# A chunked state-space pass between two graph layers: order of TensorE's work in a block's first chunk, and in the seam

## The chip, the cores and the metric

The kernel runs on one core of one Trainium2 chip. The metric is device time in microseconds: the median of three timed runs, beside which one further execution was taken with the hardware profiler.

Five engines run their own instruction streams, each in order, and meet at semaphores: TensorE (PE; PEld is its weight load), VectorE (DVE), ScalarE (ACT), GpSimd (POOL) and SyncE (SP, which issues the large transfers).

## What is computed

`x` is 4096 x 128, `adj` is 4096 x 4096, all float32. Four layers add to `x`, each on a layer-normalised copy:

```
x = x + L0_gnn(layernorm(x), adj, W, b)          # normalised adjacency times (x W^T + b)
x = x + L0_ffn(layernorm(x))                     # a Mamba-2 block, sequence of 4096 in chunks of 128
x = x + L1_gnn(layernorm(x), x2, adj, adj, ...)  # two adjacency products, two MLPs of 3 layers, merged
x = x + L1_ffn(layernorm(x))                     # 8 experts of 3 layers, soft gates
```

The part that the change touches is in the Mamba-2 block. Per chunk of 128 rows and head `h` (4 heads of 64):

```
A_cum        = cumsum(dt * A)                                   # within the chunk
Lmat[l, s]   = exp(A_cum[l] - A_cum[s])  for s <= l             # "decay"
Y_diag       = (C B^T * Lmat) (x * dt)
states       = B^T (exp(A_cum[last] - A_cum) * x * dt)          # exp(...) is "dece"
Y_off        = (C * exp(A_cum)) state_before                    # C * exp(A_cum) is "grown"
state        = exp(A_cum[last]) * state_before + states
Y            = (Y_diag + Y_off + D x) * silu(z)                 # then RMS norm and projections
```

## The kernel before, in words

**Three passes.** The adjacency matrix streams through the core three times, in 8 blocks of 512 rows (`NB`), each of 16 strips (`G`) of 512 KB. A strip is two column groups of 128; its float32 values are split into two float16 halves, and TensorE makes six products of 128x512 from it (three for each column group), all into the bank `acc_ps`. Pass 0 multiplies it with `x2` and sums its rows; pass 1 is the first graph layer's product; pass 2 is the second graph layer's product with `x`. `KINDS` says for each strip of a pass whether it comes as float32 and is split on the way (V: ScalarE makes the high half at L328, VectorE the low half at L336) or comes back already split from DRAM (H). In pass 1 the kinds are `VVVVHHVVHHHHVVHH`, in pass 2 all strips are H.

**The second pass (pass 1) also carries the Mamba-2 block.** `iter1(b, ...)` multiplies the strips of block `b` and, between them, works off the chunks of the block before, `a = b - 1`. Blocks are called here by the chunks that they work off: block 1 is `iter1(1)`, blocks 2 to 6 are a loop, block 7 is `iter1(7)` and the **seam**, block 8, is `iter1(8)`. The seam has no strips of pass 1 left; it takes the first strips of pass 2 in their place.

**TensorE's order is written out by hand.** `fill(lo, hi)` puts the strips at places `lo` to `hi - 1` there. In the seam, the table `LATE` maps a place to the strip that it takes; a place mapped to `G` takes none, and strips 14 and 15 follow after the pass, because they need the last rows of `x` (`feat`, VectorE L1429). After the places 9 to 11 come the chunks:

- `chunk_scores(a, c)` makes four things for chunk `c`. First the **transposes** of `xs` and `B` into bank b4 (L560, L561), which wait for the last activations of the convolution (`act`, ScalarE L1051). Then the **score rows**: the log decays of all heads into bank b5 (`barred`, `unpick`, and four products `pick` of 128x128). Then **B times C** into b2 (`wide`), which waits for `m` (VectorE has used the former one), `dec` and `dece` (ScalarE L1059), since b2 also held the sums that these two read. Last the **growth factors** into b7 (four products `pick` of 64 columns), which wait for `ec` and `zs`.
- `chunk_outputs(a, c)` makes the chunk's **outputs** (`decay`, `union`, 8 records) and states (`union`, `xt`), and adds the former state's part (`grown`, `state`). It waits for `y` and `st` of the chunk before.
- `chunk_project` and `chunk_squares` project the finished rows.

**The other engines in a chunk.** ScalarE, in this order: `xt` (L1065) copies the transposes, `decay` (L1068) is the exponential of the score rows, for chunk 0 a copy of C (L1072), `grown` (L1074) is the exponential of the growth factors; after chunk 0 the high half of the next block's first V strip. Ahead of chunk 0 stand a table load, `dend` and `dece` (L1058, L1059). VectorE, in this order: `decay` times B times C (L1524), `grown` times C (L1527), `y` (L1535), the state update (L1542); after chunk 0's products the low half of that same strip.

```
fill(9, 12)
if before:
    chunk_scores(a, 0)
fill(12, 13)
if before:
    chunk_scores(a, 1)
    chunk_outputs(a, 0)
```

Of the kernel before, what the change touches and what calls it, by code (L numbers as in the profile page):

```python
# [14 lines left out]
P = 128  # L15
# [5 lines left out]
G = NT // GJ  # L21
SLOTS = 8
NBUF = 4
DI, DS, NH, HD = 256, 64, 4, 64
# [9 lines left out]
SPLIT_HI, SPLIT_LO = (0, 3, 4, 5), (0, 4, 5, 6)  # L34
EXPERT_FRONT = (2, 2, 2)
EXPERT_FILL = (0, 1, 1, 0, 1, 0, 1, 1, 0, 1, 0, 0)
LATE = {12: G, 13: 12, 14: 13}
LEAD = 4
NBUF0, LEAD0 = 8, 6
SPLITS = [sum(k == "V" for k in kinds) for kinds in KINDS]  # L40
# [34 lines left out]
def wait(eng, sem, value):  # L75

    if isinstance(value, int) and value <= 0:
        return
    eng.wait_ge(sem, value)


def build(nc, x_in, x2_in, adj_in, par_in, out):
    with ExitStack() as ctx:
        def sb(name, shape):
            return ctx.enter_context(nc.sbuf_tensor(name, shape, F32))

        def sbt(name, shape, dtype):
            return ctx.enter_context(nc.sbuf_tensor(name, shape, dtype))

        def bank(name):  # L90
            return ctx.enter_context(nc.psum_tensor(name, [P, BT], F32))

        def sem(name):
            return ctx.enter_context(nc.semaphore(name))
# [44 lines left out]
        zs = wide[:, 0:2]  # L139
        xs = [wide[:, 2 + k] for k in range(2)]  # L140
        bs, bs_full = wide[0:DS, 4], wide[:, 4]
        cs, cs_twice = wide[0:DS, 5], wide[:, 5]
# [8 lines left out]
        rows = sbt("rows", [P, P], BF16)  # L151
        pick = sbt("pick", [P, CH], BF16)
# [4 lines left out]
        dec = sb("dec", [P, CH])  # L157
        dece = sb("dece", [P, 3, CH])
# [19 lines left out]
        def pc(name, lo=0, hi=None, rows=P):  # L178
            a, b = COL[name]
            return par[0:rows, a + lo:(a + hi if hi is not None else b)]  # L180
# [29 lines left out]
        b2, b3, b4, b5, b6, b7 = (bank(f"b{i}_ps") for i in range(2, 8))  # L210
# [37 lines left out]
        p1 = {n: sem("p1_" + n) for n in names1}  # L248
# [148 lines left out]
        def _(pe):  # L397
            def mm(o, l, r, start=True, stop=True, **k):
                return nc.tensor.matmul(o, l, r, start=start, stop=stop, **k)  # L399

            def adjacency(ph, b, lo, hi, halved, free_sem):

                for q in range(lo, hi):
                    if q == 0:
                        wait(pe, free_sem, b)
                    split = KINDS[ph][q] == "V"
                    if split:
                        wait(pe, lo_done, counted(ph, b, q, "V"))
                        hi_lo = buffer(ph, q)
                    else:  # L410
                        wait(pe, adj_loaded[q % SLOTS], strip_loaded(ph, b, q))
                        hi_lo = ring16[:, q % SLOTS]
                    for j in range(GJ):
                        i = q * GJ + j
                        mm(acc_ps[:], halved[:, i, 0, :], hi_lo[:, 0, j, :], start=i == 0, stop=False)
                        mm(acc_ps[:], halved[:, i, 0, :], hi_lo[:, 1, j, :], start=False, stop=False)
                        ins = mm(acc_ps[:], halved[:, i, 1, :], hi_lo[:, 0, j, :], start=False, stop=i == NT - 1)
                    ins.then_inc(split_used if split else adj_used, 1)
# [106 lines left out]
            for k in range(2):  # L525
                ins = mm(b6[:, k * P:(k + 1) * P], pc("w_out_t", k * P, (k + 1) * P), pc("w_lin"))
# [21 lines left out]
            pe.wait_ge(prep_pool, 8)  # L548
            mm(b6[:, 0:2 * CH], pc("ones", rows=NH), head_in[:].rearrange("p k c h -> p (k c h)")).then_inc(prep_pe, 1)

            def chunk_scores(a, c):
                n = C * a + c

                wait(pe, p1["act"], 4 * a + 4)
                wait(pe, p1["xT"], n)
                if c == 0:
                    wait(pe, p1["xbc"], 3 * a + 3)
                cc = slice(c * P, (c + 1) * P)
                for k in range(2):
                    nc.tensor.transpose(b4[:, k * P:(k + 1) * P], xs[k][:, cc], ident)  # L560
                nc.tensor.transpose(b4[:, DI:DI + P], bs_full[:, cc], ident).then_inc(p1["xT_ps"], 1)  # L561


                wait(pe, p1["ee"], n)
                wait(pe, p1["rows"], 3 * a + 3)
                hc = slice(c * NH, (c + 1) * NH)
                mm(b5[:].rearrange("p (h l) -> p h l", h=NH), ident16[:], barred[:].unsqueeze(1).broadcast_to([P, NH, P]),
                   stop=False, skip_group_check=True)
                mm(b5[:].rearrange("p (h l) -> p h l", h=NH), rows[:], unpick[:, hc].unsqueeze(2).broadcast_to([P, NH, P]),
                   start=False, stop=False, skip_group_check=True)  # L570
                for h in range(NH):
                    ins = mm(b5[:, h * P:(h + 1) * P], pick[:, c * NH + h:c * NH + h + 1].broadcast_to([P, P]), rows[:],
                             start=False, stop=(h == NH - 1), skip_group_check=True)
                ins.then_inc(p1["rb_ps"], 1)

                wait(pe, p1["m"], n)
                wait(pe, p1["dec"], a + 1)
                wait(pe, p1["dece"], 3 * a + 3)
                if c == 0:
                    mm(b2[:, 0:P], bs[:, cc], cs[:, cc]).then_inc(p1["gt_ps"], 1)  # L580
                else:
                    wait(pe, p1["c_twice"], a + 1)
                    mm(b2[:, 0:P], bs_full[:, cc], cs_twice[:, cc]).then_inc(p1["gt_ps"], 1)

                wait(pe, p1["ec"], n)
                wait(pe, p1["zs"], 2 * a + 2)
                for k in range(2):
                    for e in range(2):
                        h = c * NH + 2 * k + e
                        ins = mm(b7[DS * e:DS * (e + 1), k * P:(k + 1) * P], pick[:, h:h + 1].broadcast_to([P, HD]), rows[:],  # L590
                                 tile_position=(0, DS * e))
                ins.then_inc(p1["ec_ps"], 1)

            def chunk_outputs(a, c):
                n = C * a + c
# [27 lines left out]
            def chunk_project(b, a, c):  # L623
                n = C * a + c
                i = c % 2
                wait(pe, p1["y2"], n + 1)
                wait(pe, p1["x2"], n - 1)
                if c % 2:
                    wait(pe, p1["m"], C * b)
                bk = (tr_ps, b2)[c % 2]  # L630
                for k in range(2):
                    ins = mm(bk[:, 0:D], y2[i][:, k * P:(k + 1) * P], w_ol[:, k, :], start=(k == 0), stop=(k == 1))
                ins.then_inc(p1["o_ps"], 1)

            def chunk_squares(b, a, c):
                n = C * a + c
                i = c % 2
                wait(pe, p1["ssq"], n + 1)
                bk = (tr_ps, b2)[c % 2]
                for k in range(2):  # L640
                    ins = mm(bk[:, D:D + 1], y[i][:, k * P:(k + 1) * P], pc("ones", 0, 1),
                             start=(k == 0), stop=(k == 1))
                ins.then_inc(p1["ss_ps"], 1)

            def iter1(b, here, before):
                a = b - 1
                seam = isinstance(b, int) and b == NB

                def fill(lo, hi):

                    if here:
                        adjacency(1, b, lo, hi, sup16, p1["z_sb"])
                    elif seam:
                        for at in range(lo, hi):
                            q = LATE.get(at, at)
                            if q < G - 2:
                                pe.wait_ge(p1["flo"], q // 2 + 1)
                                adjacency(2, 0, q, q + 1, feat16, None)
# [14 lines left out]
                if before:  # L673
                    wait(pe, p1["xt_sb"], b)
                    wait(pe, p1["ee"], C * a)
                    for c in range(C):
                        ins = mm(b5[:, c * NH:(c + 1) * NH], xhat_t[:, c * P:(c + 1) * P],
                                 pc("w_in", 2 * DI + 2 * DS, 2 * DI + 2 * DS + NH))
# [30 lines left out]
                    nc.tensor.transpose(b5[0:CH, P:2 * P], acum, ident).then_inc(p1["rowT_ps"], 1)  # L709
                fill(9, 12)  # L710
                if before:
                    chunk_scores(a, 0)
                fill(12, 13)
                if before:
                    chunk_scores(a, 1)
                    chunk_outputs(a, 0)
                    chunk_scores(a, 2)
                    chunk_outputs(a, 1)
                    chunk_project(b, a, 0)
                    chunk_squares(b, a, 0)  # L720
                    chunk_scores(a, 3)
                    chunk_outputs(a, 2)
                    chunk_project(b, a, 1)
                    chunk_squares(b, a, 1)
                    chunk_outputs(a, 3)
# [11 lines left out]

            pe.wait_ge(w_split, 6)
            iter1(1, True, True)
            with pe.Fori(2, NB) as b:  # L740
                iter1(b, True, True)
            iter1(NB, False, True)


# [1191 lines left out]
```

## Time and profile before

| | before |
|---|---|
| median of three runs | 1009.94 us (1008.3 to 1010.64) |
| the profiled execution | 1007.13 us, its span 1005.5 us |
| PE busy | 944.0 us (94%) |
| DVE busy | 717.7 us (71%) |
| ACT busy | 605.5 us (60%) |
| POOL busy | 256.1 us (25%) |
| mean granted TensorE clock | 0.990 |

The span runs from the first to the last instruction. Matmul records are pipelined: a record may begin before the one ahead of it ends, and their ends are modelled, so starts are the surer numbers. In a timeline, a row with x8 is eight records in sequence, and the bracket at its end says how long the engine stood idle before it, and who released it. A float32 product counts as two records.

### The profile page before, as it was taken

The page shows a single profiled execution, that of the slowest core. Times are in us where ns is not written, and L with a number is a line of the kernel's source. Part 1 is how long each engine was busy: PE and PEld are TensorE (multiplying, and loading weights), DVE is VectorE, ACT ScalarE, POOL GpSimd, SP SyncE. Part 2 cuts the span into 40 slices and gives each one's busy share as a digit, 9 for nine tenths or more (in the row PEclk, how much of TensorE's full clock was granted, in tenths as well). Part 3 has the DMA queues.
Part 4 walks back from the last instruction along what each step waited for, and adds up shares of the span by engine and source line. Part 5 has one row for each costly group of instructions (what it writes and reads, how often), then busy time and mean ns, then how long its engine had stood idle before and what let it go on. Part 6 is the DMA issues. An engine that isn't in the chain of part 4 may idle for free.

```text
span 1005.5 us, 20350 instructions
## 1 busy us (share of the span) xinstructions
PE 944.0 (94%) x6134; PEld 510.4 (51%) x6134; DVE 717.7 (71%) x1747; ACT 605.5 (60%) x917; POOL 256.1 (25%) x299
## 2 busy tenths in 40 slices
PE   3989999999987899999999999989999999999987
PEld 1334444444443556465665646545555555555455
DVE  4878898888567587978788796766574656647366
ACT  4666777767534756657485662626483754838366
POOL 0324444345120325152442514230101001010100
PEclk9989999999999899999999999999999999999998
DMA  9999999999799686959687695746657475574400
GB/s 368 414 417 418 418 419 414 402 402 415 256 417 395 237 317 214 349 204 376 235 310 302 230 348 192 265 146 211 212 176 258 146 243 180 197 248 144 161 1 22
DMA packets 75562, 278.56 MB, mean 277 GB/s; under 512 B 8448, under 2 KB 8448, under 8 KB 75136
## 3 DMA queue, kind: packets, MB, share of 16 engines
q1 hardware_dynamic: 74304, 270.57, 72.4%
q10 hardware_dynamic: 576, 5.38, 1.3%
q0 software_dynamic: 640, 2.10, 0.5%
q8 instruction: 21, 0.34, 0.1%
q14 instruction: 21, 0.17, 0.0%
HBM read 208.80 MB, written 69.21 MB: 276 GB/s over the span
## 4 chain that ended last, share of the span: by engine, by line
PE 52%; ACT 14%; issue 13%; DMA 8%; DVE 7%; POOL 4%; SPq 1%; POOLq 0%; ACTq 0%; DVEq 0%
PE acc_ps L399 32%; PE b_ps L399 16%; DMA ring<-adj_dram 7%; ACT wide L1130 3%; ACT union L1128 3%; DVE x L1655 2%; ACT union L1139 1%; PE tr_ps L399 1%; DVE halves L336 1%; POOL union L1808 1%; ACT halves L328 1%; POOL y L1826 1%; ACT wide L1141 1%; POOL x L1818 1%; ACT L1040 1%
## 5 line engine op out<-in xcount | busy, mean ns | idle before, releaser
L336 DVE TENSOR_TENSOR halves<-ring,halves 128x1024 f16<-128x1024 f32 x128 | 157.9, 1256 | 41.2 <-ACT halves L328 40.8
L399 PE MATMUL acc_ps<-ring,feat 128*128 128x512 f16 x768 | 181.7, 379 | 3.7 <-DVE feat L1429 2.8
L328 ACT ACTIVATE halves<-ring 128x1024 f16<-128x1024 f32 x128 | 131.6, 1050 | 64.8 <-DMA ring<-adj_dram 38.0
L399 PEld LDWEIGHTS acc_ps<-ring,feat 128*128 128x128 f16 x768 | 73.2, 99 | 87.6 <-issue 13.5
L399 PE MATMUL acc_ps<-halves,feat 128*128 128x512 f16 x384 | 93.1, 394 | 16.6 <-DVE halves L336 16.0
L399 PE MATMUL acc_ps<-halves,sup 128*128 128x512 f16 x384 | 91.0, 383 | 3.4 <-DVE halves L336 3.2
L336 DVE TENSOR_TENSOR union<-ring,union 128x1024 f16<-128x1024 f32 x64 | 79.5, 1257 | 15.7 <-ACT union L328 15.6
L399 PE MATMUL acc_ps<-ring,sup 128*128 128x512 f16 x384 | 89.0, 379 | 0.0
L399 PE MATMUL acc_ps<-union,feat 128*128 128x512 f16 x384 | 88.3, 379 | 0.3 <-DVE union L336 0.3
L262 POOL TENSOR_TENSOR spare<-neg_half 128x1 f32<-128x1 f32 x40 | 55.0, 1376 | 124.0 <-DVE deg L1296 79.9
L399 PE MATMUL b_ps<-xt,par 128*128 128x512 f16 x288 | 75.0, 383 | 4.0 <-ACT wide L1130 2.5
L328 ACT ACTIVATE union<-ring 128x1024 f16<-128x1024 f32 x64 | 65.1, 1050 | 18.9 <-DMA ring<-adj_dram 15.5
L1720 POOL TENSOR_TENSOR rstd<-var,neg_half 128x4 f32<-128x4 f32 x24 | 26.2, 1093 | 194.2 <-DVE var L1185 194.2
L1655 DVE SCALAR_TENSOR_TENSOR x<-b_ps,gate,x 128x128 f32 (+1 forms) x256 | 71.5, 343 | 1.0 <-PE b_ps L399 0.6
L1626 DVE TENSOR_TENSOR union<-wide,union 128x512 f16<-128x512 f32 x64 | 44.3, 692 | 38.9 <-ACT wide L1130 38.4
L399 PEld LDWEIGHTS acc_ps<-halves,feat 128*128 128x128 f16 x384 | 37.4, 101 | 65.5 <-issue 24.6
L1856 POOL DMA_DIRECT2D out_dram<-x x8 | 5.0, 622 | 220.9 <-DVE x L1655 220.9
L399 PEld LDWEIGHTS acc_ps<-halves,sup 128*128 128x128 f16 x384 | 36.4, 98 | 47.0 <-DVE halves L336 4.6
L1128 ACT ACTIVATE union<-b_ps,bn_f,bn_s 128x512 f16<-128x512 f32 x64 | 51.8, 810 | 12.3 <-PE b_ps L399 12.1
L399 PEld LDWEIGHTS acc_ps<-union,feat 128*128 128x128 f16 x384 | 36.8, 98 | 44.0 <-issue 4.1
L399 PEld LDWEIGHTS acc_ps<-ring,sup 128*128 128x128 f16 x384 | 38.0, 101 | 38.9
L1808 POOL TENSOR_TENSOR union<-xt,cols 128x256 f32<-128x256 f32 x32 | 23.3, 729 | 119.1 <-ACT xt L1065 119.1
(234 smaller groups left out, 1752.0 us busy)
## 6 DMA issues: line engine op xcount, KB each, us to landing
ring<-adj_dram SPq DMA_DIRECT2D x192, 512.0 KB, 9.0
ring<-saved_halves SPq DMA_DIRECT2D x192, 512.0 KB, 4.9
saved_halves<-halves SPq DMA_DIRECT2D x96, 512.0 KB, 7.3
saved_halves<-union SPq DMA_DIRECT2D x32, 512.0 KB, 9.3
side<-x_dram SPq DMA_DIRECT2D x4, 512.0 KB, 6.6
out_dram<-x POOLq DMA_DIRECT2D x8, 256.0 KB, 3.8
x<-x_dram ACTq DMA_DIRECT2D x1, 1792.0 KB, 15.4
par<-par_dram ACTq DMA_DIRECT2D x1, 1666.5 KB, 10.2
```

The costliest lines, as they stand in the source:

```text
L262: engine.tensor_tensor(o, neg_half[:, 0:1], neg_half[:, 1:2], ALU.add)
L328: nc.scalar.activation(buffer(ph, q)[:, 0], ring[:, q % SLOTS], ACT.Copy).then_inc(hi_done, 1)
L336: dve.tensor_tensor(buffer(ph, q)[:, 1], ring[:, q % SLOTS], buffer(ph, q)[:, 0], ALU.subtract).then_inc(lo_done, 1)
L399: return nc.tensor.matmul(o, l, r, start=start, stop=stop, **k)
L1040: A(zs[:, k], bk[:], ACT.Silu).then_inc(p1["zs"], 1)
L1128: A(h16[e % 3][:, 0], src, ACT.Relu, scale=bn_s[:, e:e + 1], bias=bn_f[:, e:e + 1]).then_inc(p2["h1_hi"], 1)
L1130: A(h1[e % 2][:], src, ACT.Relu, scale=bn_s[:, e:e + 1], bias=bn_f[:, e:e + 1]).then_inc(p2["h1"], 1)
L1139: A(h2_16[k % 3][:, 0], src, ACT.Relu, scale=bn_s[:, E + k:E + k + 1], bias=bn_f[:, E + k:E + k + 1]).then_inc(p2["h2_hi"], 1)
L1626: V.tensor_tensor(h16[e % 3][:, 1], h1[e % 2][:], h16[e % 3][:, 0], ALU.subtract).then_inc(p2["h1_lo"], 1)
L1655: V.scalar_tensor_tensor(out=x[:, t0 + c, :], in0=(b2, b7)[e % 2][:, c * D:(c + 1) * D], scalar=gate[:, c, e:e + 1], in1=x[:, t0 + c, :], ...
L1720: Q.tensor_tensor(rstd[:], var[:], neg_half[:, 0:C], ALU.pow).then_inc(ln_rstd, 1)
L1808: Q.tensor_tensor(h3(xdt[i][:]), h3(xt[i][:, 0:DI]), cols[:, 1, c, :].unsqueeze(2).broadcast_to([P, NH, HD]), ALU.mult).then_inc(p1["xdt"], 1)
```

## The change

In `chunk_scores` the last two parts become functions. For chunks 1 to 3 their order stays: B times C, then the growth factors. For chunk 0 it is now the growth factors, then what is handed in as `between` (the strip at place 12), then B times C. In the seam, `LATE` takes strip 11 out of place 11, puts it at place 13 where strip 12 was, and strip 12 at place 14, ahead of strip 13, at the end of the iteration.

```
-LATE = {12: G, 13: 12, 14: 13}
+LATE = {11: G, 12: G, 13: 11, 14: 12, 15: 13}
...
-            def chunk_scores(a, c):
+            def chunk_scores(a, c, between=None):
...
-                wait(pe, p1["m"], n)
-                wait(pe, p1["dec"], a + 1)
-                wait(pe, p1["dece"], 3 * a + 3)
+                def scores():
+
+                    wait(pe, p1["m"], n)
+                    wait(pe, p1["dec"], a + 1)
+                    wait(pe, p1["dece"], 3 * a + 3)
+                    if c == 0:
+                        mm(b2[:, 0:P], bs[:, cc], cs[:, cc]).then_inc(p1["gt_ps"], 1)
+                    else:
+                        wait(pe, p1["c_twice"], a + 1)
+                        mm(b2[:, 0:P], bs_full[:, cc], cs_twice[:, cc]).then_inc(p1["gt_ps"], 1)
+
+                def growth():
+
+                    wait(pe, p1["ec"], n)
+                    wait(pe, p1["zs"], 2 * a + 2)
...
                 if c == 0:
-                    mm(b2[:, 0:P], bs[:, cc], cs[:, cc]).then_inc(p1["gt_ps"], 1)
+                    growth()
+                    between()
+                    scores()
                 else:
...
+                    scores()
+                    growth()
...
                 fill(9, 12)
                 if before:
-                    chunk_scores(a, 0)
-                fill(12, 13)
-                if before:
+                    chunk_scores(a, 0, lambda: fill(12, 13))
                     chunk_scores(a, 1)
```

TensorE in block 1, at chunk 0 (the loop of blocks 2 to 6 and block 7 read alike). The row `wide` into `b2_ps` is B times C, `pick` of 64x128 are the growth factors, `acc_ps` is strip 12, and the last two are chunk 1's transposes:

```order
 L399 MATMUL b5_ps<-unpick,rows 128x512
 L399 MATMUL b5_ps<-rows,pick 128x128 x4
-L399 MATMUL b2_ps<-wide 128x128
-L399 MATMUL b7_ps<-rows,pick 64x128 x4
-L399 MATMUL acc_ps<-halves,sup 128x512 x6
+L399 MATMUL b7_ps<-rows,pick 64x128 x4
+L399 MATMUL acc_ps<-halves,sup 128x512 x6
+L399 MATMUL b2_ps<-wide 128x128
 L560 MATMUL b4_ps<-par,wide 128x128 x2
 L561 MATMUL b4_ps<-par,wide 128x128
```

B times C moved behind strip 12; the growth factors and the strip each moved one place ahead.

TensorE in the seam, around chunk 0. `acc_ps` of x18 are strips 9 to 11, of x12 strips 9 and 10:

```order
-L399 MATMUL acc_ps<-ring,feat 128x512 x18
-L560 MATMUL b4_ps<-par,wide 128x128 x2
-L561 MATMUL b4_ps<-par,wide 128x128
-L399 MATMUL b5_ps<-barred,ident16 128x512
-L399 MATMUL b5_ps<-unpick,rows 128x512
-L399 MATMUL b5_ps<-rows,pick 128x128 x4
-L399 MATMUL b2_ps<-wide 128x128
-L399 MATMUL b7_ps<-rows,pick 64x128 x4
```

```order
+L399 MATMUL acc_ps<-ring,feat 128x512 x12
+L560 MATMUL b4_ps<-par,wide 128x128 x2
+L561 MATMUL b4_ps<-par,wide 128x128
+L399 MATMUL b5_ps<-barred,ident16 128x512
+L399 MATMUL b5_ps<-unpick,rows 128x512
+L399 MATMUL b5_ps<-rows,pick 128x128 x4
+L399 MATMUL b7_ps<-rows,pick 64x128 x4
+L399 MATMUL b2_ps<-wide 128x128
```

Strip 11 (six products) left the place ahead of the transposes, and the growth factors and B times C changed places with nothing between them. The streams of the other engines and of SP are the same.

## Rows read from the trace of the kernel before

**Rows 1.** The page, busy time of an engine, share of the span, instructions.

```profile
PE 944.0 (94%) x6134; PEld 510.4 (51%) x6134; DVE 717.7 (71%) x1747; ACT 605.5 (60%) x917; POOL 256.1 (25%) x299
```

**Rows 2.** Who TensorE waited for, 300 to 715 us: total, times, longest.

```profile
PE b_ps L399 <- ACT dece L1059: 5.2, 7, 0.7
```

**Rows 3.** Timeline of TensorE, block 2: start us, us, engine, line, operation, idle before.

```profile
380.29 0.43 PE L560 MATMUL b_ps<-par,wide 128*128 128x128 f32 x2 [1.18 <-ACT wide L1051]
...
381.10 0.39 PE L399 MATMUL b_ps<-rows,pick 128*128 128x128 bf16 x4
382.23 0.46 PE L399 MATMUL b_ps<-wide 64*128 64x128 f32 x2 [0.74 <-ACT dece L1059]
382.61 0.30 PE L399 MATMUL b_ps<-rows,pick 128*64 128x128 bf16 x4
382.85 1.47 PE L399 MATMUL acc_ps<-halves,sup 128*128 128x512 f16 x6
384.15 0.38 PE L560 MATMUL b_ps<-par,wide 128*128 128x128 f32 x2
...
384.91 0.39 PE L399 MATMUL b_ps<-rows,pick 128*128 128x128 bf16 x4
385.13 0.44 PE L399 MATMUL b_ps<-wide 128*128 128x128 f32 x2
...
388.52 0.61 PE L399 MATMUL b_ps<-decay,union 128*64 128x128 f32 x8
...
394.84 0.66 PE L399 MATMUL b_ps<-decay,union 128*64 128x128 f32 x8 [0.16 <-issue]
```

**Rows 4.** Timeline of ScalarE, block 2.

```profile
380.18 1.28 ACT L1058 ACT_TABLE_LOAD   x1
...
383.71 0.38 ACT L1074 ACTIVATE grown<-b_ps 128x256 f32<-128x256 f32 x1
383.99 1.05 ACT L328 ACTIVATE halves<-ring 128x1024 f16<-128x1024 f32 x1
```

**Rows 5.** Timeline of VectorE, block 2.

```profile
383.06 0.69 DVE L1524 TENSOR_TENSOR decay<-decay,b_ps 128x512 f32<-128x512 f32 x1 [1.08 <-ACT decay L1068]
384.12 0.43 DVE L1527 TENSOR_TENSOR grown<-grown,wide 128x256 f32<-128x256 f32 x1 [0.37 <-ACT grown L1074]
385.07 1.23 DVE L336 TENSOR_TENSOR halves<-ring,halves 128x1024 f16<-128x1024 f32 x1 [0.52 <-ACT halves L328]
...
387.71 0.47 DVE L1542 SCALAR_TENSOR_TENSOR state<-state,dend,b_ps 128x64 f32<-128x64 f32 x2
...
394.27 0.47 DVE L1542 SCALAR_TENSOR_TENSOR state<-state,dend,b_ps 128x64 f32<-128x64 f32 x2
```

**Rows 6.** Timelines of VectorE and TensorE, block 7, chunks 0 and 1.

```profile
603.57 0.67 DVE L1524 TENSOR_TENSOR decay<-decay,b_ps 128x512 f32<-128x512 f32 x1
...
604.77 0.44 PE L399 MATMUL b_ps<-wide 128*128 128x128 f32 x2
```

**Rows 7.** Timelines of TensorE, ScalarE and VectorE, seam.

```profile
639.50 4.05 PE L399 MATMUL acc_ps<-ring,feat 128*128 128x512 f16 x18
643.38 0.38 PE L560 MATMUL b_ps<-par,wide 128*128 128x128 f32 x2
...
665.87 1.47 PE L399 MATMUL acc_ps<-ring,feat 128*128 128x512 f16 x6 [2.26 <-DVE feat L1429]
...
641.88 1.33 ACT L1051 ACTIVATE wide<-union,par 128x512 f32<-128x512 f32 x2
...
647.17 0.43 DVE L1527 TENSOR_TENSOR grown<-grown,wide 128x256 f32<-128x256 f32 x1 [0.37 <-ACT grown L1074]
```

**Rows 8.** Busy time by stretch, blocks 1 and 2 (PEclk third from last); TensorE in block 1.

```profile
333.00:339.80 6.80, 6.75 (x25) 3.68 (x26) 2.34 (x3) 4.87 (x10) 1.23 (x2) 0.50 0.68 266
378.00:383.00 5.00, 3.08 (x22) 1.62 (x20) 3.89 (x8) 4.85 (x10) 0.30 (x1) 1.00 0.96 255
...
333.05 0.69 PE L560 MATMUL b_ps<-par,wide 128*128 128x128 f32 x2 [2.40 <-ACT wide L1051]
```

More of the change, by code:

```diff
@@ L574, in chunk_scores @@
                 ins.then_inc(p1["rb_ps"], 1)
-                wait(pe, p1["m"], n)
-                wait(pe, p1["dec"], a + 1)
-                wait(pe, p1["dece"], 3 * a + 3)
+                def scores():
[10 more added lines that the diff above has]
+                    wait(pe, p1["zs"], 2 * a + 2)
+                    for k in range(2):
+                        for e in range(2):
+                            h = c * NH + 2 * k + e
+                            ins = mm(b7[DS * e:DS * (e + 1), k * P:(k + 1) * P], pick[:, h:h + 1].broadcast_to([P, HD]), rows[:],
+                                     tile_position=(0, DS * e))
+                    ins.then_inc(p1["ec_ps"], 1)
                 if c == 0:
-                    mm(b2[:, 0:P], bs[:, cc], cs[:, cc]).then_inc(p1["gt_ps"], 1)
-                else:
[L582 to L592, printed above, removed]
+                    growth()
+                    between()
+                    scores()
+                else:
+                    scores()
+                    growth()
             def chunk_outputs(a, c):
```

## The prediction

> **What bounds the kernel now.** I read the page first: TensorE is busy for 94% of the span [rows 1], so a microsecond counts where TensorE stands still or where its next work is held. Then the list of who waited for whom on TensorE, over the second pass (300 to 715 us): the largest entry is the one that the change aims at, B times C waiting for `dece` of ScalarE, 7 times 0.74 us, 5.2 us in all [rows 2]. There are eight blocks of rows in this pass, so one of them, the first, has no such wait. Then the timelines of the three engines around one block. I take the second block; the distances used below stand alike in blocks 2 to 6, five times.
>
> I count from T = 380.29, the start of chunk 0's transposes [rows 3]. On TensorE the score rows follow, then B times C at 382.23, then the growth factors, strip 12 at 382.85, and chunk 1's transposes at 384.15. The reader is to see that from there TensorE works without a gap up to the outputs of chunk 3, which start at 394.84 after 0.16 us of waiting. ScalarE at the same time runs in one row from the table load at 380.18 to the end of the growth exponential, 383.71 + 0.38 = 384.09, and goes on with the first strip of the next block, which ends at 383.99 + 1.05 = 385.04 [rows 4]. VectorE waits 0.52 us for just that strip (its subtraction starts at 385.07), and after it runs without a gap to the end of chunk 0's state update, 387.71 + 0.47 = 388.18 [rows 5]. So two chains run side by side from T: one on TensorE, and one of ScalarE and VectorE that TensorE does not feed in this stretch. They meet at the outputs of chunk 1, which wait for `y` and `st` of chunk 0. TensorE starts them at 388.52, only 0.34 after the state update's end. That small distance decides the forecast.
>
> **The change part by part.**
>
> *The swap in chunk 0 of blocks 2 to 6.* In chunk 1, where nothing waits, B times C starts 385.13 - 384.91 = 0.22 after the last score-row group [rows 3]. So in chunk 0 TensorE was ready for it at 381.10 + 0.22 = 381.32, and lost 382.23 - 381.32 = 0.91 us (the 0.74 is counted from a modelled end). Now the growth factors start at 381.32. They need the previous block's exponential and gates, both old. Strip 12 follows 0.24 later (382.85 - 382.61) at 381.56, then 1.30 later (384.15 - 382.85) B times C at 382.86, past the old start 382.23 that `dece` had set, so without a wait. Its row lasts 0.46 to 383.32, and 0.38 after its start chunk 1's transposes begin, at 383.24 in place of 384.15. The wait is gone and TensorE is 0.91 ahead.
>
> What is late next? VectorE's product with the decay tile now waits for B times C and moves from 383.06 to about 383.35, ending at 384.05. B times C of chunk 1 needs that bank and is ready at 385.13 - 0.91 = 384.22: met, barely. The product with the growth tile starts at 384.12 as before, since ScalarE's exponential ends at 384.09 either way. The strip's subtraction starts at 385.07 as before, because ScalarE delivers its half at 385.04 either way. Hence the state update still ends at 388.18. The outputs of chunk 1 could start at 388.52 - 0.91 = 387.61, but wait for it. From one such wait in the trace, state update ending at 394.27 + 0.47 = 394.74 and outputs of chunk 3 starting at 394.84 [rows 3, 5], the way costs 0.10: start at 388.28. The gain is 0.24. After a wait the first product of that group takes 0.66, without one 0.61, so 0.05 goes back. I take **0.2 us per block**, with bounds 0.15 and 0.30 (no restart cost and 0.04 of way). What follows in the block is fed by these outputs, so it keeps the lead. Five blocks: 1.0 us (0.75 to 1.5).
>
> *Block 7.* The third pass has no strip to split, so ScalarE and VectorE have no strip here. VectorE is late for another reason: its product with the decay tile ran only at 603.57 to 604.24, after other work of its own [rows 6]. B times C of chunk 1, at 604.77 so far, then starts at 604.24 + 0.10 = 604.34. Gain 0.43, less 0.05: **0.4** (0.3 to 0.5).
>
> *Block 1.* No wait on `dece` there, so **0** (0 to 0.1).
>
> *The seam (block 8).* Three strips ran in 643.38 - 639.50 = 3.88 ahead of T, 1.29 each [rows 7]. With strip 11 gone TensorE is ready at 642.09, but the second activation that T needs ends at 641.88 + 1.33 = 643.21. T moves by about 0.1, and 1.2 us of idle time stands in place of the strip. From T on ScalarE's row again decides: VectorE's product with the growth tile waited 0.37 for it, ended at 647.60, and the outputs of chunk 0 need it. Nothing ahead of it in that row is touched. At the end, strips 12 and 13 now run where strip 13 ran alone, before strip 14, for which TensorE waited 2.26 us for VectorE's `feat` [rows 7]. That covers another 1.30. Without that cover the strip would cost 1.30. SP's order is the same. Its reloads of the slots of strips 11 and 12 go out later, and are first read after strip 15. The seam gives **0.05** (-0.1 to 0.1).
>
> *Sum.* 1.0 + 0.4 + 0 + 0.05 = 1.45, bounds 0.95 to 2.2. The profiled execution took 1007.13 us with a span of 1005.5, and would take 1005.7. It is 2.8 below the median of the three timed runs, 1009.94, to which I carry the same difference: **1008.5 us**, 0.14% less. About 0.2%, 2.0 us, is what a measurement of this kernel can tell from no change (its three runs lie between 1008.3 and 1010.64), so the likeliest verdict is no difference, with the gain leaning to the fast side.
>
> **The rivals.**
>
> *A: all of the wait comes back.* 7 times 0.74 is 5.2 us: 1004.7. For it: TensorE shows no other idle time in these chunks. Against it: the state update's end, 0.34 ahead of the outputs of chunk 1, in a chain of ScalarE and VectorE that starts at T.
>
> *B, slower: TensorE's clock falls in the seam.* TensorE will stand idle 1.2 us ahead of T and again some 0.4 at B times C. In the first block it was idle for 2.40 us ahead of T, and then had a granted clock of 0.50 (1.2 GHz) for the 6.80 us from 333 [rows 8]. Half of that, 3.4, is lost work. If that happens in the seam, some 0.4 of it falls on the wait at B times C, and the sum is -1.45 + 3.0 = +1.55: 1011.5. It decides if the clock falls below 1.00 between 643 and 650. Against it: from 378 to 383, in the second block, TensorE was busy for only 3.08 of 5.00 us and kept 1.00 [rows 8]. The Trainium skill, "TensorE: Matmul & The Clock Gate", Part 1 (The HAM clock gate), says that the low clock is the state of rest and that activity releases it, which speaks against putting a gap where a strip stood. By that rule the seam would lose those 3.0 us, and the time would be 1011.5. The first block's rows agree with it, the second block's show that a gap of 1.18 us is not enough.
>
> *C: the change does not reach the end.* T of a block is set by a chain that begins with the load of a strip and ends with ScalarE's activations (T waited 1.18 us for them in the second block [rows 3]). I read that load as released by TensorE, so that it moves along. If instead the transfers keep their own pace, the lead of blocks 2 to 6 is eaten at the next T, and only block 7's 0.4 and the seam's 0.05 are left: 1009.5.
>
> **How the numbers follow.** My sum: 0.72, A: 0.08, B: 0.08, C: 0.12. Within my sum's case the line at 2.0 us lies 0.55 above the sum, inside both its bounds and the scatter of the runs, so I give 0.25 of the 0.72 to faster and 0.46 to no difference. With A all faster, C nearly all no difference, and B split between no difference and slower: faster 0.33, same 0.60, slower 0.07. The range: the largest sum, 2.2, below the lowest run, 1008.3, is 1006.1; the high end takes in C with the scatter above the median (0.7): 1010.2. I take 1006.0 to 1010.3. A and most of B stay out.
>
> **What would show it.** In the changed profile the waits of B times C on `dece` should be gone in blocks 2 to 7 (a short one may stay in the seam), and in blocks 2 to 6 a new wait of some 0.5 us should stand before the outputs of chunk 1, released by VectorE's state update, which should end 7.9 us after T as before. T should follow T some 0.2 us sooner in each of those blocks. Strip 14's wait for `feat` should shrink from 2.26 to about 1. I am wrong if the outputs of chunk 1 start earlier than 7.9 us after T (A), if the granted clock leaves 1.00 in the seam (B), or if the wait at T grows by what the chunks gained (C).

## The result, and the profile after

The changed kernel takes 1004.89 us in the median of 11 runs (1002.0 to 1007.22), the kernel before 1007.92 in as many beside it (1006.61 to 1010.64). The ratio is **0.9965, 95% interval 0.9952 to 0.9978**: 2.2 to 4.8 us less. The prediction had said 1008.5 and 1.45 us less. So two things missed. The base was one: the median of the three runs that were known, 1009.94, lies 2.0 above that of the eleven. The gain was the other: it is twice the forecast, and outside its bounds of 0.95 to 2.2.

The profiled execution took 1005.06 us, its span 1003.3. The page's row of busy times, for [rows 1]:

```profile
PE 947.4 (94%) x6134; PEld 510.7 (51%) x6134; DVE 715.7 (71%) x1747; ACT 605.4 (60%) x917; POOL 259.0 (26%) x299
```

Who TensorE waited for, 300 to 715 us: total, times, longest. It answers to [rows 2].

```profile
PE b_ps L560 <- ACT wide L1061: 5.0, 5, 1.6
...
PE b_ps L399 <- issue: 2.9, 15, 0.6
PE acc_ps L399 <- DVE feat L1439: 1.5, 2, 1.0
...
PE b_ps L399 <- ACT dece L1069: 0.6, 1, 0.6
```

Of the seven waits for `dece` one is left, in the seam, and "issue" has more entries than before: short ones ahead of outputs. (Lines are ten higher than before.) TensorE in block 2, which answers to [rows 3]; the last row is the next block's first transposes:

```profile
378.68 0.43 PE L560 MATMUL b_ps<-par,wide 128*128 128x128 f32 x2 [1.62 <-ACT wide L1061]
...
379.49 0.62 PE L399 MATMUL b_ps<-rows,pick 128*128 128x128 bf16 x8
380.04 1.47 PE L399 MATMUL acc_ps<-halves,sup 128*128 128x512 f16 x6
381.44 0.48 PE L399 MATMUL b_ps<-wide 64*128 64x128 f32 x2
381.86 0.44 PE L560 MATMUL b_ps<-par,wide 128*128 128x128 f32 x2
...
386.15 0.30 PE L399 MATMUL b_ps<-rows,pick 128*64 128x128 bf16 x4
386.62 0.66 PE L399 MATMUL b_ps<-decay,union 128*64 128x128 f32 x8 [0.17 <-issue]
...
393.00 0.66 PE L399 MATMUL b_ps<-decay,union 128*64 128x128 f32 x8 [0.16 <-issue]
...
400.45 0.54 PE L676 MATMUL b_ps<-par,z_t 128*128 128x128 f32 x3
```

VectorE in the same stretch, for [rows 5]:

```profile
382.04 0.69 DVE L1534 TENSOR_TENSOR decay<-decay,b_ps 128x512 f32<-128x512 f32 x1 [2.11 <-PE b_ps L399]
...
383.46 1.23 DVE L336 TENSOR_TENSOR halves<-ring,halves 128x1024 f16<-128x1024 f32 x1 [0.40 <-ACT halves L328]
...
386.05 0.47 DVE L1552 SCALAR_TENSOR_TENSOR state<-state,dend,b_ps 128x64 f32<-128x64 f32 x2
```

T is 378.68. Chunk 1's transposes follow at 3.18 (before 3.86), the outputs of chunk 1 at 7.94 (8.23) and those of chunk 3 at 14.32 (14.55). The state update ends at 386.52, 7.84 after T, and the outputs start 0.10 behind it. From T to the next block's first transposes it is 21.77 (before 402.29 - 380.29 = 22.00).

Block by block, from T to the next block's transposes, the two profiled executions differ by 2.55 in block 1 (24.39 to 21.84), by 0.24 in each of blocks 2 to 6, and by 0.44 in block 7. Against that the seam, from its T to the end, is 1.37 longer (362.08 to 363.45), and what lies between and ahead takes 0.68 longer. That makes the 2.14 between the spans. So the largest term by far in this pair is one that the prediction put at nothing, and in the seam there is a loss. In both the clock differs. The stretches behind T in block 1, and in the seam (granted clock third from last), for [rows 8]:

```profile
333.50:340.30 6.80, 6.75 (x61) 4.45 (x62) 3.39 (x6) 5.91 (x13) 2.67 (x4) 1.00 0.83 330
...
642.00:645.50 3.50, 3.50 (x21) 2.44 (x23) 1.35 (x3) 2.63 (x6) 2.45 (x4) 0.51 0.38 146
```

And TensorE in the seam, for [rows 7]: T, B times C, strip 14.

```profile
639.87 0.44 PE L560 MATMUL b_ps<-par,wide 128*128 128x128 f32 x2 [1.01 <-ACT wide L1061]
...
641.88 0.60 PE L399 MATMUL b_ps<-wide 64*128 64x128 f32 x2 [0.57 <-ACT dece L1069]
...
663.77 1.04 PE L399 MATMUL acc_ps<-ring,feat 128*128 128x512 f16 x4 [0.96 <-DVE feat L1439]
```

Block 1, at half clock before, is at full clock here. The seam is at half for 3.4 us from 642.05, just behind the wait at B times C.

### The profile page after: what moved, and what is told of

Read it like the earlier page. It is cut to its first block, busy times and chain, and to the rows that moved or that the text cites. A ratio compares the mean times of both kernels' runs of the same rounds, so it can differ in the third digit from the quotient of the medians.

```text
span 1003.3 us, 20350 instructions
## 1 busy us (share of the span) xinstructions
PE 947.4 (94%) x6134; PEld 510.7 (51%) x6134; DVE 715.7 (71%) x1747; ACT 605.4 (60%) x917; POOL 259.0 (26%) x299
## 4 chain that ended last, share of the span: by engine, by line
PE 53%; ACT 14%; issue 14%; DMA 8%; DVE 6%; POOL 4%; SPq 1%; POOLq 0%; ACTq 0%; DVEq 0%
PE acc_ps L399 33%; PE b_ps L399 17%; DMA ring<-adj_dram 7%; ACT wide L1140 3%; ACT union L1138 3%; DVE x L1665 2%; ACT union L1149 1%; PE tr_ps L399 1%; POOL union L1818 1%; ACT halves L328 1%; POOL y L1836 1%; ACT wide L1151 1%; POOL x L1828 1%; ACT L1050 1%; PE tr_ps L430 1%
```

## The experiments

In the quotes, theory 1 is the prediction's: two chains from T meet at the outputs of chunk 1, and VectorE's state update caps TensorE's lead. Theory 2 looks for the missing gain in the seam's new table. The first quotes each number a rival of their own as theory 3; the theory 3 of the later ones is another, and is told in its place. T to the next transposes is the distance from a block's T to the next block's first transposes. A ratio is against the kernel before on the same chip.

### Which part carries the gain

*The swap alone.*

```
-LATE = {11: G, 12: G, 13: 11, 14: 12, 15: 13}
+LATE = {12: G, 13: 12, 14: 13}
```

> The swap in chunk 0 as in the change, LATE as before: the seam keeps strip 11 ahead of its transposes. Theory 1 (the lead is cut off by the state update of chunk 0, and what the change gained beyond that is the place where TensorE's clock was low, which is another in each execution): in blocks 2 to 6 the outputs of chunk 1 start 7.94 us after T, those of chunk 3 14.32 after T (8.23 and 14.55 before), in block 7 the latter 14.1; sum 1.7 us, ratio 0.998. Theory 2 (moving strip 11 is worth more than I gave it, and makes up the rest of the measured 3 to 3.5 us): this kernel loses half of the change's gain, ratio 0.998 too, but in its trace the seam from T to the span's end is 1.5 to 2 us longer than in the changed kernel at the same clock. Theory 3 (the whole wait comes back in the end): ratio 0.995.

Measured: ratio 0.9968 (0.9955 to 0.9982). Outputs of chunk 1 at 7.93 in blocks 2 to 6, T to the next transposes 21.76, block 7 21.8.

*The table alone*, with the old order of chunk 0.

> Only LATE as in the change, chunk 0 in the old order. Theory 1: nothing within 0.5 us, ratio 1.000; TensorE stands idle some 1.1 us ahead of the seam's T and strip 14's wait shrinks from 2.26 to about 1. If the clock falls in the seam in its profiled execution, T to the outputs of chunk 1 takes about 8.4 us there in place of 7.0. Theory 2 (the seam makes up the rest): 1.5 to 2 us faster, ratio 0.998 to 0.9985.

Measured: 1.0003 (0.9986 to 1.0020). Outputs of chunk 1 at 8.23. In this execution too the clock fell in the seam (0.50 from 643.7). The swap carries the gain; theory 2 is out. Block 1, though in the old order, had the full clock here, and took 22.08, not 24.39.

### What caps the lead

*Growth factors first, but the strip behind B times C.*

```
                     growth()
-                    between()
                     scores()
+                    between()
```

> The full change, but in chunk 0 only the growth factors stand ahead of B times C, and strip 12 stays behind it. TensorE then waits for dece again, some 0.5 us, in blocks 2 to 7. Theory 1: the outputs of chunk 1 can start 8.23 - 0.24 = 7.99 us after T, just when the state update lets them, so blocks 2 to 6 gain the same 0.25 as with the whole change; only block 7 keeps 0.24 of its 0.44. Ratio to before within 0.0005 of the whole change's, and chunks 1.4 us shorter in all. Theory 3 (what counts is how much of the wait on dece is filled): a quarter of the change's gain, ratio 0.999.

Measured: 0.9978 (0.9964 to 0.9992). TensorE in its block 2, T at 378.72:

```profile
380.65 0.46 PE L399 MATMUL b_ps<-wide 64*128 64x128 f32 x2 [0.51 <-ACT dece L1069]
381.04 1.47 PE L399 MATMUL acc_ps<-halves,sup 128*128 128x512 f16 x6
...
386.72 0.50 PE L399 MATMUL b_ps<-decay,union 128*64 128x128 f32 x6
```

A wait of 0.51 is back, and the outputs of chunk 1 still start at 8.00, and those of chunk 3 at 14.32 as in the full change. In blocks 2 to 6 the strip's place is worth 0.06 at the one and nothing at the other. Only block 7 lost by it (22.02 in place of 21.8). The ratio itself was expected within 0.0005 of the full change's 0.9965 and lies 0.0013 from it; the two intervals overlap.

*The full change, and the next block's first V strip split later*, so that ScalarE and VectorE reach chunk 1 sooner.

```
-SPLIT_HI, SPLIT_LO = (0, 3, 4, 5), (0, 4, 5, 6)
+SPLIT_HI, SPLIT_LO = (2, 3, 4, 5), (3, 4, 5, 6)
```

> The full change, and the next block's first V strip is split later: its high half on ScalarE after chunk 2's products (step 2 in place of 0), its low half on VectorE after chunk 2's state update (step 3 in place of 0). Theory 1 (this strip is what holds VectorE's state update of chunk 0, and with it TensorE's lead): state update of chunk 0 ends some 6.7 us after T in place of 7.9, the outputs of chunk 1 start 7.5 after T and no longer wait, those of chunk 3 13.8 to 13.9; 0.45 us more per block in blocks 1 to 6, 2.5 to 3 us in all, ratio 0.993 to 0.994 to before. Theory 3 (the lead was already whole): no change against the changed kernel, ratio 0.9965.

Measured: 0.9942 (0.9923 to 0.9961), 1001.64 us in the median of six. Its block 2, TensorE:

```profile
379.05 0.43 PE L560 MATMUL b_ps<-par,wide 128*128 128x128 f32 x2 [1.48 <-ACT wide L1061]
...
386.65 0.61 PE L399 MATMUL b_ps<-decay,union 128*64 128x128 f32 x8
```

and VectorE's state update there:

```profile
385.83 0.47 DVE L1552 SCALAR_TENSOR_TENSOR state<-state,dend,b_ps 128x64 f32<-128x64 f32 x2
```

The update ends 7.25 after T in place of 7.84 (6.7 was expected), and the outputs start at 7.60 without a wait (7.5 was expected): 0.34 sooner than in the changed kernel, and 0.39 at the next transposes (21.38), in blocks 2 to 6; in block 1 it is 0.46. The cap was where the prediction had put it.

*The late split in the old order.*

> The kernel before, with the next block's first V strip split later (high half at the second place in place of the first, low half one place later), and nothing of the swap. Theory 1 (the chunk's two chains meet at the outputs of chunk 1; in the old order TensorE's own row, held 0.9 us by dece, arrives last): freeing ScalarE and VectorE earlier changes nothing while TensorE is late, so the outputs of chunk 1 stay at 8.2 us after T in blocks 1 to 6 and the ratio is 1.000 (0.999 to 1.001). Rival (the late strip brings its 0.4 us per block by itself, whatever TensorE's order): outputs of chunk 1 at 7.8 or less after T, some 2.4 us in all, ratio 0.9976.

Measured: 1.0003 (0.9985 to 1.0022), outputs of chunk 1 at 8.23 in blocks 2 to 7. The chain of ScalarE and VectorE shortened alone brings nothing, TensorE's alone 0.24, both together 0.62 per block. Block 1 took 25.15 here.

*Swap and late split, with the seam's old table.*

> The swap and the late split of the strip, with the seam's table as it was before. Theory 1: the gains of the chunks stand, 0.69 in block 1, 0.62 in each of blocks 2 to 6 and 0.43 in block 7, 4.2 us in all, and the seam, whose strip 11 is back ahead of T, keeps the clock at 1.00: T to end 361.8 to 362.3, ratio 0.9958 (0.994 to 0.997). Rival (the new table is worth something once the chunks are faster): slower than the same kernel with the new table, whose ratio was 0.9942, by 1 us or more.

Measured: 0.996 (0.994 to 0.9979), T to end in the seam 361.9, clock 1.00. The intervals of the two versions overlap; which table is better with them isn't settled. Both beat the kernel before. Over the changed kernel the traces give the late split 0.39 in each of five blocks and 0.46 in block 1, 2.4 us. With the new table the two ratios against the kernel before, 0.9942 and 0.9965, differ by as much; with the old one, 0.996 and 0.9968, by 0.8 us. The intervals overlap in both pairs, so the size in the whole time isn't settled.

### The rest of the gain

At full clock block 1 gains 0.24 too (22.08 to 21.84). With 1.2 in blocks 2 to 6 and 0.44 in block 7 the distances make **1.9**. The measured gain is about 3. The open 1 us could be scatter, or block 1's clock.

*The swap in block 1 alone.*

> The swap in block 1 alone; blocks 2 to 7 in the old order, the seam's table as before. Theory 1 with every block counted at full clock: block 1 gains 0.23 (its outputs of chunk 1 at 8.0 after T, its next block's first transposes 21.84 after T against 22.07), ratio 0.9998 (0.9985 to 1.001). Rival (block 1 pays for the low clock in most executions of the old order, as in the profiled one, and the swap takes that away): 22.07 or 24.08 against 21.84, some 2 us in most executions, ratio 0.998 or below.

Measured: 0.9981 (0.9966 to 0.9996). Theory 1's 0.9998 lies outside: one block's swap brings 0.4 to 3.4 us, more than the 0.24 of its distances. In its block 2, still in the old order, the clock fell at 380.15, as the wait for `dece` ended (380.11), and that block took 23.59 in place of 22.0.

*The kernel before, once more.*

> The kernel before, unchanged. If the low clock after T in block 1 (10.31 us from T to the outputs of chunk 1) belongs to that one execution, this one has 8.30 there, its span is about 2 us shorter or the low clock lies elsewhere; if it belongs to the order of the code, 10.3 again. The ratio should be 1.000 and its interval shows what five rounds can tell apart.

Measured: 0.9991 (0.9974 to 1.0009), the reading error of such a comparison. Block 1 took 22.08; the clock behind its T was 1.00. (In the kernel before, the quote's 10.31 from T to the outputs of chunk 1 is 10.62 counted from the transposes.)

From here on **theory 3**: TensorE's wait for `dece` costs more than its 0.9 us, because after an idle stretch ahead of T it is one more in which the clock falls to half, and that costs the block 1.5 to 3 us. One execution more of the kernel before, and one of the changed kernel:

> The kernel before once more, one look, for the place of the clock's falls. Theory 3: about an even chance that a fall begins in one of the waits for dece of blocks 1 to 7 or just ahead of T; where one does, that block is 1.5 to 3 us longer. Rival: falls anywhere, no more often there than in the changed kernel.

> The changed kernel once more, one look. Theory 3: no fall begins between T and the outputs of chunk 1 in blocks 1 to 7 (none did in five executions of the new order); T to next transposes 21.8, block 7 21.82. In the seam, where strip 11 no longer stands ahead of T, a fall may come (outputs of chunk 1 at 8.4 after T) or not (7.1). Rival: a fall in a chunk 0 of blocks 1 to 7 here too, at 1.5 us or more.

The kernel before, TensorE in block 1 (T, B times C), and the stretch from within the wait on:

```profile
333.88 0.44 PE L560 MATMUL b_ps<-par,wide 128*128 128x128 f32 x2 [2.40 <-ACT wide L1051]
...
335.89 0.76 PE L399 MATMUL b_ps<-wide 64*128 64x128 f32 x2 [0.81 <-ACT dece L1059]
...
335.40:342.10 6.70, 6.21 (x25) 3.44 (x27) 2.34 (x3) 4.10 (x9) 2.38 (x4) 0.50 0.62 251
```

B times C waits from 335.08 to 335.89. The clock falls inside, at 335.34, and stays at 0.50 (1.2 GHz) for 6.8 us; the block took 25.00. In the changed kernel's second execution no block from 1 to 7 shows a fall, and in the seam there was none either: 362.25 from T to the end, against 363.45 with the fall. So the fall in the seam is a matter of the execution, and costs 1.2 (in the run of the table alone, 363.83 with a fall, 1.6).

*The wait filled.* The old order, with products for nothing in the wait, so that nothing starts sooner:

```
+                if c == 0:
+                    wait(pe, p1["ec"], n)
+                    wait(pe, p1["zs"], 2 * a + 2)
+                    for k in [0, 1] * 3:
+                        for e in range(2):
+                            h = c * NH + 2 * k + e
+                            mm(b7[DS * e:DS * (e + 1), k * P:(k + 1) * P], pick[:, h:h + 1].broadcast_to([P, HD]), rows[:],
+                               tile_position=(0, DS * e))
                 wait(pe, p1["m"], n)
```

> The kernel before, in the old order, with TensorE's wait for dece filled: chunk 0's growth factors are made three times more ahead of B times C (12 products, 0.72 us of the 0.91), into the bank that the real ones then overwrite. Nothing starts earlier: B times C at 1.94 after T, outputs of chunk 1 at 8.23, next block's transposes at 22.0. Theory 3 (beside its 0.9 us the wait is a stretch in which the granted clock can fall to half; two of five executions of the old order had a fall that began in this wait, at a price of 3.1 and 1.6 us): with the wait filled no fall begins there, and the ratio is below 1, 0.999 (0.9975 to 1.000). Rival (the falls are spread by chance and have nothing to do with the wait; the gain beyond the chunks' distances is scatter): 1.000 or a little above, and falls after T as before.

> The same filling on top of the late split of the strip, old order (that kernel without the filling: ratio 1.0003, with a fall in the wait of block 1). Theory 3: no fall begins in a wait for dece, outputs of chunk 1 at 8.23, ratio 0.999 (0.9975 to 1.000), below 1.0003 by some 1.3 us. Rival: 1.0003 or a little above.

Measured: 0.9986 (0.9966 to 1.0006), and with the late split 0.9993 (0.9977 to 1.0009). Both lie below 1, as theory 3 has it, but both intervals hold 1: by themselves they settle nothing. No fall began in a wait for `dece`. In the first one the clock fell in block 1 right at T, behind the idle stretch that was not filled:

```profile
332.78 0.60 PE L560 MATMUL b_ps<-par,wide 128*128 128x128 f32 x2 [2.41 <-ACT wide L1060]
...
333.00:336.30 3.30, 3.30 (x23) 2.10 (x21) 0.00 (x0) 3.14 (x7) 1.04 (x2) 0.50 1.00 398
```

The kernel before fell at that place too [rows 8], and stayed low for 6.8 us, without a wait at B times C, since its score rows ran that long; here it was 3.4, and the block took 23.20 in place of 24.39. Why it was shorter isn't shown.

*Both idle stretches of block 1 filled.* The waits for `dece` are filled in every block as before, and in block 1 the stretch ahead of T too, with eight constant products:

```
...
                 fill(9, 12)
+                if isinstance(b, int) and b == 1:
+                    wait(pe, p1["ec"], C * a)
+                    wait(pe, p1["zs"], 2 * a + 2)
+                    for _ in range(8):
+                        mm(b7[:].rearrange("p (h l) -> p h l", h=NH), ident16[:], barred[:].unsqueeze(1).broadcast_to([P, NH, P]))
```

> The kernel before, old order, with the waits for dece filled as in warm_wait, and in block 1 also the wait of 2.4 us ahead of T (eight constant products of 128x512, 1.8 us). All starts as before: outputs of chunk 1 at 8.23 (8.30 in block 1), next block's transposes at 22.0 (22.07). Theory 3 (idle stretches of TensorE here let the granted clock fall, which costs the old order about 1 us in the mean): no fall between T and the outputs of chunk 3 in blocks 1 to 7, ratio 0.999 (0.997 to 0.9998). Rival (scatter): ratio 1.000 or a little above.

Measured: **0.9979 (0.9962 to 0.9995)**. TensorE in block 1 (the filling, T, B times C) and the clock behind T:

```profile
330.81 1.89 PE L399 MATMUL b_ps<-barred,ident 128*128 128x512 bf16 x8
333.38 0.44 PE L560 MATMUL b_ps<-par,wide 128*128 128x128 f32 x2 [0.68 <-ACT wide L1065]
...
335.39 0.46 PE L399 MATMUL b_ps<-wide 64*128 64x128 f32 x2 [0.35 <-ACT dece L1073]
...
333.40:340.20 6.80, 6.45 (x69) 4.38 (x69) 3.07 (x5) 5.87 (x12) 2.73 (x4) 1.00 0.64 259
```

Every block keeps the old distances (outputs of chunk 1 at 8.31 in block 1 and 8.23 in the others, next transposes at 22.08 and 22.00), more work is done, and the kernel is 0.5 to 3.8 us faster. Of what was compared here, only the clock is left to differ. No run fills the stretch ahead of T alone, so the two fillings aren't told apart.

*The other way round: a longer wait.* B times C of chunk 0 (`bc` below) ahead of the score rows.

```
...
+                for part in ((bc, score_rows) if c == 0 else (score_rows, bc)):
+                    part()
```

> The kernel before with B times C of chunk 0 ahead of the score rows: TensorE then stands idle for some 1.5 us for dece in place of 0.9, and the score rows, the growth factors and the strip follow 0.7 later. At full clock the outputs of chunk 1 come about 0.7 later, 8.9 after T, and the span is some 5 us longer. Theory 3: falls of the granted clock begin in that wait in several of blocks 1 to 7 (block 1 above all), each 1.5 to 3 us more. Rival: none, or as few as before.

Measured: a span of 1019.7, and four falls in the blocks. TensorE in block 1, and the clock from 334.00, 429.60, 477.40 and 569.60 on, in blocks 1, 3, 4 and 6:

```profile
333.37 0.44 PE L560 MATMUL b_ps<-par,wide 128*128 128x128 f32 x2 [2.51 <-ACT wide L1058]
...
335.38 0.76 PE L399 MATMUL b_ps<-wide 64*128 64x128 f32 x2 [1.46 <-ACT dece L1066]
...
334.00:340.80 6.80, 5.42 (x21) 2.74 (x22) 1.71 (x3) 4.16 (x9) 1.23 (x2) 0.50 0.71 284
...
429.60:433.00 3.40, 3.35 (x15) 1.69 (x16) 0.53 (x1) 1.50 (x3) 1.22 (x2) 0.50 0.95 378
477.40:480.80 3.40, 3.40 (x14) 1.65 (x12) 1.90 (x3) 2.53 (x4) 0.61 (x1) 0.50 0.94 360
569.40:569.60 0.20, 0.20 (x5) 0.11 (x2) 0.00 (x0) 0.20 (x1) 0.20 (x1) 0.92 0.60 225
569.60:573.00 3.40, 3.40 (x11) 1.63 (x10) 2.17 (x3) 2.50 (x5) 0.41 (x1) 0.50 0.84 324
```

Blocks 2, 5 and 7, at full clock, have their outputs of chunk 1 at 9.0 after T, as expected. Blocks 3, 4 and 6 are 1.5 to 1.6 longer than block 2, block 1 is 2.6 longer. In blocks 1 and 3 the fall begins within the wait; in 4 and 6 it begins 1.3 and 1.5 after the wait's end, so the wait is followed by a fall, not always at once. In blocks 2 to 7 the length of the wait tells: at 1.39 three of six had a fall, at 0.74 (seven executions of the old order) one of 42, and with the wait gone, filled or cut to 0.5 (nine executions) none of 54. The Trainium skill, "TensorE: Matmul & The Clock Gate", Part 1 (The HAM clock gate), calls the low clock the default that activity releases: this run, with the wait lengthened, and the one with both stretches filled agree.

> The kernel before, one look more. Theory 3: a fall in or just ahead of a chunk 0 of blocks 1 to 7 in about one execution of two, at 1.5 to 3 us. Rival: none here.

Measured: idle for 2.42 ahead of T, a fall in block 1's wait (337.01; the wait is 336.85 to 337.66), 24.98 to the next transposes.

Block 1 over all executions, sorted by how long TensorE stood idle ahead of T:

| kernel | idle ahead of T | wait for `dece` | fall in block 1 | T to next transposes |
|---|---|---|---|---|
| table alone, before (2nd) | 0.87, 1.50 | left open | none | 22.08, 22.08 |
| before (1st) | 2.40 | left open | at T | 24.39 |
| before (3rd, 4th) | 2.40, 2.42 | left open | in the wait | 25.00, 24.98 |
| late split, old order | 3.34 | left open | in the wait | 25.15 |
| changed (both), swap in block 1 alone | 1.33, 1.68, 0.75 | gone | none | 21.84 |
| swap alone | 2.43 | gone | none | 21.84 |
| late split with swap, old table | 2.74 | gone | none | 21.38 |
| wait filled | 2.41 | filled | at T | 23.20 |
| wait filled, late split | 2.41 | filled | none | 22.07 |

With 2.4 us or more ahead of T, all four executions with the open wait fell, and one of four with the wait gone or filled. Left out are three with little idle time ahead of T and no fall (0.72 with the growth factors first, 0.72 with swap, late split and the new table, 0.68 with both stretches filled), and the longer wait, which fell (2.51). These are few executions, and one of the four, the first, fell at T, ahead of the wait, so the wait did not begin that fall. How much of block 1's falls belongs to the wait and how much to the stretch ahead of T is open.

How long that stretch is depends on the clock too. All five executions in which the clock was at half for 6.8 us from 311 to 313 on (both of the changed kernel, the table alone, the second of the kernel before, the swap in block 1 alone) have only 0.75 to 1.68 ahead of T, and none of them fell in block 1, whatever the order. So the missing falls of the changed kernel can't be put down to the swap by its own two executions.

## Why the prediction was wrong, by its own steps

**The swap in blocks 2 to 6: right.** Forecast 0.2 per block, measured 0.24, and by the way that it named: TensorE ahead at chunk 1's transposes, the state update at 7.84 after T (forecast 7.89), the outputs of chunk 1 behind it by 0.10 (forecast 0.10). The late split and its run without the swap show the cap. Two smaller sizes were off: B times C came at 2.76 after T, not 2.57, so that TensorE's lead there was 0.68 and not 0.91, and the new wait lasted 0.34 by the starts (0.17 by the modelled end), not 0.5. The cap hid both.

**Block 7: right in the first execution.** 0.4 forecast (0.3 to 0.5), 0.44 measured. In the second it was 0.63: there TensorE waited 0.48 ahead of T, and the outputs of chunk 1 came at 7.60 in place of 7.80.

**Block 1: the step that failed.** It said: "No wait on `dece` there, so **0** (0 to 0.1)." The list of waits has seven entries for eight blocks, but block 1 had no wait there only because its score rows ran at half clock in that execution, which [rows 8] had shown. At full clock the wait is there (0.81), and the swap brings 0.24. The run with the swap in block 1 alone measured the whole term: 0.4 to 3.4 in place of 0 to 0.1. What exceeds 0.24 is put down here to the clock. The kernel before has a fall in block 1 in three of its four executions, at 2.31, 2.92 and 2.90 above 22.08, 2.0 in the mean of the four. The changed kernel has none in its two, but both had little idle time ahead of T; with 2.4 us or more there the swap has two executions, swap alone and late split with the old table, and neither fell. So the sum should have been 1.9 for distances, up to 2.0 for the clock in block 1, and some 0.6 against it for the seam (a fall at 1.2 in one of two executions): at most 3.3, beside the 3.0 between the medians. The sizes of the clock's terms rest on few executions. That the clock is worth something by itself rests on the filled kernel's 0.9979, 0.5 to 3.8 us.

**The seam.** Forecast 0.05, with no fall; strip 14's wait is 0.96 (forecast about 1), and the idle time ahead of T is 1.01 (forecast 1.2). The table alone measured 1.0003. Rival B's mechanism is there: the clock does fall in the seam, in the changed kernel's first execution and in that of the table alone, and not in three others with the new table. Its price was put too high, 3.0 against 1.2 and 1.6. The old table has a fall in the seam as well: at 664 to 667, around strip 14's wait of 2.25, in six of its twelve executions, but T to the end is 361.8 to 362.8 with it and, but for the run with the longer wait, 361.9 to 362.1 without. With the new table, where that wait is 0.96, none of five fell there. Rival B's error was to see the clock only as a loss in the seam, where an idle stretch is added, and not as a gain in block 1, where one is taken away, though the same rows were read for it.

**Rival A** fell (7.94, not earlier). Its 1004.7 lies beside the measured 1004.89 by luck: it was carried to the same base, and its gain of 5.2 is above the measured 2.2 to 4.8.

**Rival C** isn't settled by the changed kernel. T of block 7 stands 218.31 behind T of block 2, before 219.64: 1.33 less, of which the five chunks gave 1.2. But the second execution has 219.42, and the three others of the kernel before 219.69, 218.56 and 219.53, a scatter as large as the lead. With the late split it is plainer: 215.36 and 215.89 with the swap, 218.93 without it, 3.0 to 3.6 less where five times 0.62 is 3.1. That lead wasn't eaten at the next T.

**The base.** The difference was carried to the median of three runs, 1009.94, which lay 2.0 above that of eleven; the profiled execution, 1007.13, was nearer.

## What to carry to other kernels

Ask of each wait on TensorE what the clock does in and behind it, in more than one execution: a wait of 0.8 us here is worth 0.24 by its distances, and where a fall of the clock began in it or at its end, the block was 1.6 to 3.1 us longer. A block that lacks a wait which all its like have should be looked at with the granted clock beside it, before it is taken as free of it. And where two chains meet, shorten both: the late split alone brought nothing, the swap alone 0.24 per block, both 0.62.

## What was not expected of the hardware

Products that compute nothing, put into idle stretches ahead of and inside a wait, made the kernel faster: 0.9979 with 104 more records on TensorE. A fall of the clock cost 1.1 to 3.1 us in block 1, depending on where it began and whether it lasted 3.4 or 6.8 us. Ahead of T no cost shows: in the changed kernel the clock was at half for 6.8 us from 310.96, and T followed the block's first transposes by 28.94, against 28.87 in the kernel before, which had no fall there; what shrank was TensorE's idle time ahead of T, 1.33 against 2.40.
